# An RK4 scan on one core: three of four stages combined by TensorE in PSUM instead of by VectorE

## The chip, the core and the metric

The kernel runs on one core of one Trainium2 chip. Its engines each follow their own instruction stream, in order, and meet at semaphores: TensorE (PE in the profile, its weight loads PEld) multiplies, VectorE (DVE) and ScalarE (ACT) work element by element, GpSimd (POOL) does small preparations, SyncE (SP) starts transfers. The metric is the device time of one execution in microseconds, the median of several; lower is better.

## What is computed

The input passes a scan of 128 time steps of a coupled oscillator network, then an attention block, a second small attention and a feed-forward block. Only the scan is touched. One step is a classical Runge-Kutta step of fourth order for a state (q, p), each 8 batches by 256 neurons; it has four stages, and every stage needs a tanh of its state and a product with a 256x256 matrix:

```python
def _derivative(q, p, drive, coupling, bias):
    i_couple = jnp.tanh(q) @ coupling.T
    dq = q - q ** 3 / 3.0 - p + drive + i_couple + bias
    dp = EPSILON * (q + ALPHA - BETA * p)
    return (dq, dp)

def _rk4_step(q, p, drive, coupling, bias):
    dq1, dp1 = _derivative(q, p, drive, coupling, bias)
    dq2, dp2 = _derivative(q + 0.5 * DT * dq1, p + 0.5 * DT * dp1, drive, coupling, bias)
    dq3, dp3 = _derivative(q + 0.5 * DT * dq2, p + 0.5 * DT * dp2, drive, coupling, bias)
    dq4, dp4 = _derivative(q + DT * dq3, p + DT * dp3, drive, coupling, bias)
    q_next = q + DT / 6.0 * (dq1 + 2 * dq2 + 2 * dq3 + dq4)
    p_next = p + DT / 6.0 * (dp1 + 2 * dp2 + 2 * dp3 + dp4)
    return (jnp.clip(q_next, -CLAMP, CLAMP), jnp.clip(p_next, -CLAMP, CLAMP))
```

Stage 2 cannot begin before stage 1 has its derivative, step 2 not before step 1 is done: the scan is one chain of 512 stages.

## The kernel before

A state is one tile of 128 partitions by 16 columns (2 halves of 256 neurons, 8 batches). The semaphores and the order on each engine are written out by hand. In the code the stages are s = 0 to 3. The loop over `now` (1 to 128) stands three times, once in the ScalarE block, once in the VectorE block and once in the TensorE block.

One stage goes around four engines' stops:

- ScalarE: `tanh(s)` reads the state `q_act` from PSUM and writes `th`, also in PSUM (L446). Behind it stand `squared` (L449, the square that the cubic term needs) and `halved` (L452, a float16 copy of the state).
- VectorE: `low_tanh` (L675) subtracts from `th` a guess of the tanh (`hi23` or `hi41`, float16) that was worked out earlier; what is left, `th_lo`, is the correction. `cubic` (L680) makes `poly`, the linear and cubic term. For stages 1 to 3 one more instruction makes `base` from it.
- TensorE: before the correction is there, it has summed in one PSUM region (`summed`) the drive (high and low part), float16 corrections for q and p, eight products of the guess with the high and low half of the coupling matrix (`c_hi`, `c_lo`), and p in two parts; then it waits for `th_lo` and adds four products with it (L968, `product`). All of these are float16.
- VectorE: `combine` (L691) scales that sum and adds `base`, once into `q_act` for the next tanh and once into SBUF, `q[s]`, for everything else.

Between these VectorE does the bookkeeping of the step: sums for q and p (`q_sum`, `p_sum`, `p_next`), the clipping of both (`clipped`, L695: `trace` is the clipped q, `p1` the clipped p), the guesses of later states (`guess23`, `guess41`), and in 95 of the steps one 64-column piece of a weight split (`w_lo`, L717). ScalarE's `spread_p` (L456, L457) makes float16 and scaled copies of `p1` for the next step; it stands at the end of stage 3, ahead of the next step's `tanh(0)`. GpSimd prepares scaled identity matrices (`p_diag`, `diag`) before the scan and then idles until the scan is over.

The drive of later steps is split into a high and a low float16 part in chunks of 16 steps, on ScalarE (`drive_high`) and VectorE (`drive_low`).

Of the kernel before, what the change touches and what calls it, by code (L numbers as in the profile page):

```python
# [40 lines left out]
STEP = [0.5 * DT, 0.5 * DT, DT, DT / 6.0]  # L41
LINEAR = [1.0 + 0.5 * DT, 0.5 * DT, DT, 1.0 / 3.0 + DT / 6.0]
CUBIC = [0.5 * DT / 3.0, 0.5 * DT / 3.0, DT / 3.0, DT / 18.0]
# [15 lines left out]
UNITS = [1.0, -E2, -2.0 * E2, E2 * E2 * BETA, 2.0 * E2 * E2 * BETA]  # L59
PLUS, Q_ONCE, Q_TWICE, Q_BACK2, Q_BACK3 = range(len(UNITS))  # L60
P_UNITS = [-1.0, 1.0 - P_OF_P[0], 1.0 - P_OF_P[1], 1.0 - P_OF_P[2]]
MINUS, P_BACK1, P_BACK2, P_BACK3 = range(len(P_UNITS))


BOUNDS = [-CLAMP, CLAMP, -CLAMP + -P_SHIFT, CLAMP + -P_SHIFT, 0.5 * DT, -P_SHIFT]
LOW, HIGH, P_LOW, P_HIGH, HALF_STEP, P_START = range(len(UNITS), len(UNITS) + len(BOUNDS))
# [11 lines left out]
def fhn_attention_ffn(nc, x_feat, x_tok, cond_feat, cond_row, coupling_t, bias, wq_t, wk_t, wv_t,  # L78
                      wo, gamma, beta, wq2_t, wk2_t, wv2_e, wo2, w_gate_up_t, w_down_t, out):
    with ExitStack() as ctx:  # L80
# [3 lines left out]
        def sem(name):  # L84
# [43 lines left out]
        down_of = sb("down_of", [1, 4])  # L128
        down_by = sb("down_by", [1, 4])
        p_diag = sb("p_diag", [P, len(P_UNITS), P], F16)  # L130
# [3 lines left out]
        bias_d = sb("bias_d", [P, NC])  # L134
        xn = sb("xn", [P, B, N])
        d_hi, d_lo = [xn[:, i * 4:(i + 1) * 4, :].rearrange("p b n -> p (b n)").bitcast(F16)
                      .rearrange("p (t c) -> p t c", c=COLS) for i in range(2)]
        q = sb("q", [P, 4, COLS])
        q_half = sb("q_half", [P, 3, COLS], F16)
# [4 lines left out]
        p_hi = sb("p_hi", [P, 2, COLS], F16)  # L144
        p_lo = sb("p_lo", [P, 2, COLS], F16)
        p_kept = sb("p_kept", [P, COLS])
        p_sum1, p_sum2, p_sum3, p_next = [sb(n, [P, COLS]) for n in ("p_sum1", "p_sum2", "p_sum3", "p_next")]
        square = sb("square", [P, 4, COLS])
        q_sum1 = sb("q_sum1", [P, COLS])
        q_sum2 = sb("q_sum2", [P, COLS])  # L150
        x_step = sb("x_step", [P, COLS])
# [4 lines left out]
        base = sb("base", [P, 4, COLS])  # L156
        th = psum[:, 2, 0:COLS]
        q_act = psum[:, 3, 0:COLS]

        summed = psum[:, :, 0:COLS].rearrange("p (s b) n -> p s b n", s=2)[:, :, 0, :]  # L160
# [10 lines left out]
        resid = sb("resid", [P, B, N])  # L171
        stats = sb("stats", [P, B, 6])
# [74 lines left out]
        diag_first = sem("diag_first")  # L247
        diag_act = sem("diag_act")
        diag_pool = sem("diag_pool")
        p_diag_done = sem("p_diag_done")  # L250


        act_ready = [sem(f"act_ready{s}") for s in range(4)]
# [1029 lines left out]
```

## Time and profile before

| | us |
|---|---|
| median of 3 runs | 656.42 |
| lowest and highest | 653.63, 657.12 |
| the profiled execution | 655.39 |
| its span, first to last instruction | 653.6 |
| DVE busy | 560.2 (86%) |
| PE busy, PE weight loads | 472.7 (72%), 393.9 (60%) |
| ACT busy | 334.1 (51%) |

The instructions here are so small that most of their time is fixed: a 128x16 operation on VectorE lasts about 0.17 us, but the next one on the same engine can start about 0.09 us after it started. Busy shares count such overlapping instructions once. What matters in a chain of stages is therefore when an instruction starts after its input is there, and that is read from the timeline, row by row.

### The profile page before, as it was taken

To read this page: it belongs to the slowest core of one execution; us is meant where nothing else is said; L and a number is where in the kernel's file an instruction comes from. 1 tells how busy PE (TensorE), PEld (TensorE's weight loads), DVE (VectorE), ACT (ScalarE), POOL (GpSimd) and SP (SyncE) were. 2 spreads that over 40 slices of the span, in tenths; PEclk is the share of its full clock that TensorE was granted. 3 is DMA by queue.
4 is the path that set the end of the run, shared out by engine and by line. 5 is a ranking of instruction groups with operands and counts; after the bars stand their busy time and mean duration, and the time that the engine had idled before them with its cause. 6 is when DMAs were issued, how large, how long until landed. Compare 5 with 4: busy or idle time off the path is not lost.

```text
span 653.6 us, 26965 instructions
## 1 busy us (share of the span) xinstructions
PE 472.7 (72%) x9815; PEld 393.9 (60%) x9815; DVE 560.2 (86%) x4434; ACT 334.1 (51%) x2159; POOL 11.1 (2%) x34
## 2 busy tenths in 40 slices
PE   3667666766667676666666666667776667999997
PEld 3555555555555555555555555555555556777897
DVE  6988999989999899999999899989999897656476
ACT  4444554445555555555555555555555555345463
POOL 3000000000000000000000000000000003000000
PEclk9999999999999999999999999999999999998899
DMA  4000000000000111100000000000000000000001
GB/s 152 19 19 19 20 19 19 19 19 20 19 19 19 35 36 33 37 3 4 3 3 3 3 5 3 3 3 3 4 3 3 3 4 0 2 0 2 2 1 65
DMA packets 6501, 10.48 MB, mean 16 GB/s; under 512 B 1744, under 2 KB 3040, under 8 KB 6368
## 3 DMA queue, kind: packets, MB, share of 16 engines
q1 hardware_dynamic: 6368, 8.76, 4.4%
q8 instruction: 77, 1.26, 0.8%
q14 instruction: 56, 0.46, 0.2%
HBM read 7.70 MB, written 1.05 MB: 13 GB/s over the span
## 4 chain that ended last, share of the span: by engine, by line
DVE 70%; PE 19%; issue 7%; ACT 2%; DVEq 1%; DMA 0%
DVE psum L691 14%; DVE th_lo L675 9%; DVE q L691 6%; DVE poly L680 6%; PE psum L968 5%; DVE guess L670 5%; DVE trace L695 4%; DVE p_next L670 3%; DVE p_sum L670 3%; DVE p L695 3%; DVE back L670 3%; DVE w_lo L717 2%; PE psum L1173 2%; PE psum L1174 2%; PE psum L1175 2%
## 5 line engine op out<-in xcount | busy, mean ns | idle before, releaser
L968 PE MATMUL psum<-th_lo,c_hi 128*128 128x8 f16 x2048 | 137.9, 173 | 133.6 <-DVE th_lo L675 127.3
L968 PEld LDWEIGHTS psum<-th_lo,c_hi 128*128 128x128 f16 x2048 | 94.6, 107 | 180.1 <-DVE th_lo L675 162.5
L446 ACT ACTIVATE psum<-psum 128x16 f32<-128x16 f32 x512 | 86.0, 168 | 212.6 <-DVE psum L691 205.9
L975 PE MATMUL psum<-p_hi,p_diag 128*128 128x16 f16 x896 | 158.5, 177 | 31.1 <-DVE p_lo L685 31.1
L968 PE MATMUL psum<-hi,c_hi 128*128 128x8 f16 x2048 | 154.2, 168 | 0.0
L968 PE MATMUL psum<-hi,c_lo 128*128 128x8 f16 x2048 | 154.2, 168 | 0.0
L968 PEld LDWEIGHTS psum<-hi,c_lo 128*128 128x128 f16 x2048 | 121.7, 104 | 0.0
L968 PEld LDWEIGHTS psum<-hi,c_hi 128*128 128x128 f16 x2048 | 121.5, 104 | 0.0
L975 PEld LDWEIGHTS psum<-p_hi,p_diag 128*128 128x128 f16 x896 | 94.9, 106 | 41.9 <-DVE p_lo L685 41.9
L972 PE MATMUL psum<-xn,diag 128*128 128x16 f16 x1024 | 102.7, 174 | 3.0 <-DVE xn L661 3.0
L691 DVE SCALAR_TENSOR_TENSOR psum<-psum,base 128x16 f32<-128x16 f32 x384 | 70.0, 182 | 31.8 <-PE psum L968 1.0
L975 PE MATMUL psum<-p_lo,p_diag 128*128 128x16 f16 x512 | 89.2, 174 | 0.0
L675 DVE TENSOR_TENSOR th_lo<-psum,hi 128x16 f16<-128x16 f32 x512 | 88.3, 172 | 0.0
L972 PE MATMUL psum<-q_half,diag 128*128 128x16 f16 x640 | 83.1, 178 | 0.0
L972 PEld LDWEIGHTS psum<-xn,diag 128*128 128x128 f16 x1024 | 66.9, 104 | 3.1 <-DVE c_lo L649 3.1
L449 ACT ACTIVATE square<-psum 128x16 f32<-128x16 f32 x384 | 68.4, 178 | 0.0
L680 DVE SCALAR_TENSOR_TENSOR poly<-square,q 128x16 f32<-128x16 f32 x385 | 67.2, 175 | 0.0
L691 DVE SCALAR_TENSOR_TENSOR q<-psum,base 128x16 f32<-128x16 f32 x384 | 62.8, 163 | 0.4 <-issue 0.4
L972 PEld LDWEIGHTS psum<-q_half,diag 128*128 128x128 f16 x640 | 53.7, 104 | 4.1
L452 ACT ACTIVATE q_half<-q 128x16 f16<-128x16 f32 x257 | 55.8, 217 | 0.2
L975 PEld LDWEIGHTS psum<-p_lo,p_diag 128*128 128x128 f16 x512 | 54.8, 107 | 0.0
L456 ACT ACTIVATE p_hi<-p 128x16 f16<-128x16 f32 x128 | 27.6, 216 | 38.6 <-DVE p L695 35.6
(178 smaller groups left out, 1035.7 us busy)
## 6 DMA issues: line engine op xcount, KB each, us to landing
w_ffn<-in_w_gate_up_t SPq DMA_DIRECT2D x8, 256.0 KB, 2.8
w_ffn<-in_w_down_t SPq DMA_DIRECT2D x4, 256.0 KB, 3.0
xt<-in_x_tok SPq DMA_DIRECT2D x4, 256.0 KB, 3.2
hm<-in_cond_row SPq DMA_DIRECT2D x4, 256.0 KB, 3.6
out_y<-xt SPq DMA_DIRECT2D x8, 128.0 KB, 1.8
qtok<-in_x_feat SPq DMA_DIRECT2D x1, 896.0 KB, 4.8
ct<-in_coupling_t SPq DMA_DIRECT2D x1, 256.0 KB, 2.6
wqt<-in_wq_t SPq DMA_DIRECT2D x1, 256.0 KB, 5.0
```

What stands on the lines that cost most here:

```text
L446: nc.scalar.activation(th, q_act, ACT.Tanh, scale=down).then_inc(tanh_ready[s], 1)
L449: nc.scalar.activation(square[:, s, :], state, ACT.Square, scale=cubic[s]).then_inc(square_ready[s], 1)
L452: nc.scalar.activation(q_half[:, s, :], state, ACT.Copy, scale=down).then_inc(half_ready[s], 1)
L456: nc.scalar.activation(p_hi[:, now % 2, :], p1[:, :], ACT.Copy).then_inc(p_hi_ready, 1)
L670: return stt(out=dst, in0=a, scalar=scalar, in1=b, op0=ALU.mult, op1=op1)
L675: nc.vector.tensor_tensor(th_lo[:, :], th, hi[:, :], ALU.subtract).then_inc(lo_ready[s], 1)
L680: stt(out=poly[:, s, :], in0=square[:, s, :], scalar=LINEAR[s], in1=state, op0=ALU.subtract, op1=ALU.mult).then_inc(poly_ready[s], 1)
L691: stt(out=dst, in0=summed[:, s % 2, :], scalar=STEP[s], in1=rest, op0=ALU.mult, op1=ALU.add if s else ALU.subtract).then_inc(ready, 1)
L695: return stt(out=dst, in0=raw, scalar=unit[:, low:low + 1], in1=high[:, :], op0=ALU.max, op1=ALU.min)
L968: return mm(summed[:, s % 2, m * B:(m + 1) * B], part[:, k, m * P:(m + 1) * P], moving[:, k * B:(k + 1) * B], start=False, stop=stop)
L972: mm(summed[:, s % 2, :], diag[:, which, :], moving, start=start, stop=False)
L975: mm(summed[:, s % 2, :], p_diag[:, which, :], moving, start=False, stop=False)
```

## The change

The unit of the state is changed so that the product of the coupling matrix and the tanh is already an increment of the state (`c_hi` and `c_lo` hold half a step times the coupling, `c3_hi` and `c3_lo` a sixth of a step). The drive is no longer split in two; it is one float32 tile, `drive`.

- Each stage has a PSUM bank of its own, `state[0]` to `state[3]`.
- For stages 1, 2 and 3, TensorE adds everything: the eight products of the guess, a seed (`seed1`, `seed2` or `q_sum2`, float32, through an identity matrix), two float16 corrections, the four products with `th_lo`, and last `poly`, in float32 through minus the identity (`cubed`). `tanh` and `squared` of the next stage then read `state[s]` from PSUM.
- VectorE combines only stage 0, with `poly[0]`. That is now two instructions: `curve` from the square, and the product with the clipped q1 (`trace`), which is clipped straight from `state[3]`.
- New small VectorE instructions: `slope`, `seed1`, `seed2`, `q_less`, `r2_q`, `r3_q`. Gone are three `combine` pairs, three `base` and `p_lo`. `p_next` moves from ahead of `low_tanh(3)` to behind `cubic(3)`, and `slope` follows the clipping of p.
- GpSimd makes `c3` and `c3_lo` (512 columns each) before stage 3 of the first step, with a copy on ScalarE between them.

```diff
-            def combine(s, dst, ready):
-
-                rest = base[:, s, :] if s else poly[:, 0, :]
-                stt(out=dst, in0=summed[:, s % 2, :], scalar=STEP[s], in1=rest, op0=ALU.mult,
-                    op1=ALU.add if s else ALU.subtract).then_inc(ready, 1)
...
+            def sloped(now):
+                dve.wait_ge(p_ready, now)
+                if (now - 1) % FIRST == 0:
+                    dve.wait_ge(drive_done, 2 * ((now - 1) // FIRST) + 2)
+                axpy(slope[:, :], p1[:, :], -HALF_H, drive[:, now - 1, :]).then_inc(slope_ready, 1)
...
+                low_tanh(0, hi41, now)
+                dve.wait_ge(square_ready[0], now)
+                nc.vector.tensor_scalar(curve[:, :], square[:, 0, :], CUBE_LIMIT if now > 1 else NO_LIMIT, LINEAR[0],
+                                        ALU.min, ALU.subtract).then_inc(curve_ready, 1)
                 if now > 1:
...
+                    clipped(trace[:, now - 2, :], state[3], LOW, q_high).then_inc(clip_ready, 1)
...
+                nc.vector.tensor_tensor(poly[:, 0, :], curve[:, :], q1, ALU.mult).then_inc(poly_ready[0], 1)
+                dve.wait_ge(poly_ready[0], now)
+                dve.wait_ge(coupled[0], now)
+                nc.vector.tensor_tensor(q_act, state[0], poly[:, 0, :], ALU.subtract).then_inc(act_ready, 1)
...
+                low_tanh(3, hi41, now)
+                cubic(3, state[2], now)
                 if now < T:
...
+                    axpy(p_next[:, :], state[2], 2.0 * NEXT_Q[3], p_sum3[:, :]).then_inc(p_next_ready, 1)
+                    axpy(guess23[:, :], state[2], 4.0, back[:, :]).then_inc(guess23_ready, 1)
+                    dve.wait_ge(p_next_ready, now)
                     clipped(p1[:, :], p_next[:, :], P_LOW, p_high).then_inc(p_ready, 1)
...
+                    sloped(now + 1)
...
+            def cubed(s, now):
+                pe.wait_ge(poly_ready[s], now)
+                add(s, minus, poly[:, s, :], stop=True).then_inc(coupled[s], 1)
...
+                high_products(2, hi23)
+                pe.wait_ge(seed2_ready, now)
+                add(2, ident[:, :], seed2[:, :])
...
+                pe.wait_ge(q_16_ready[1], now)
+                add(2, diag[:, Q_HALF, :], q_16[:, 1, :])
+                add(2, diag[:, P_BACK2, :], p_now)
+                low_products(2, now)
+                cubed(2, now)
...
+                if now == 1:
+                    pe.wait_ge(c3_split, 1)
+                pe.wait_ge(hi41_ready, now + 1)
+                high_products(3, hi41)
...
+                act.wait_ge(coupled[2], now)
+                tanh(3, state[2])
+                squared(3, state[2])
...
+                    act.wait_ge(coupled[3], now - 1)
+                    tanh(0, state[3])
+                    squared(0, state[3])
...
+            nc.gpsimd.tensor_scalar(c3.rearrange("p k n -> p (k n)"), ct[:, :, :].rearrange("p k n -> p (k n)"),
+                                    unit[:, BY_SIXTH:BY_SIXTH + 1], None, ALU.mult).then_inc(c3_made, 1)
+            pool.wait_ge(c3_hi_done, 1)
+            nc.gpsimd.tensor_tensor(c3_lo, c3, c3_hi, ALU.subtract).then_inc(c3_split, 1)
```

Stage 2 on TensorE stood like this before (`xn` holds the drive's two parts, `q_half` and `p_hi` the corrections):

```order
L972 MATMUL psum<-xn,diag 128x16 x2
L972 MATMUL psum<-q_half,diag 128x16 [waits half_ready1]
L975 MATMUL psum<-p_hi,p_diag 128x16
L972 MATMUL psum<-q_half,diag 128x16
L968 MATMUL psum<-hi23,c_lo 128x8 x2
...
L975 MATMUL psum<-p_hi,p_diag 128x16
L975 MATMUL psum<-p_lo,p_diag 128x16
L968 MATMUL psum<-th_lo,c_hi 128x8 [waits lo_ready2]
L968 MATMUL psum<-th_lo,c_hi 128x8 x3
```

and stands like this now (`resid` as a weight is minus the identity here, stored in a tile that is free during the scan):

```order
L977 MATMUL psum<-hi23,c_lo 128x8 x2
...
L981 MATMUL psum<-seed2,ident 128x16 [waits seed2_ready]
L981 MATMUL psum<-q_16,diag 128x16 [waits q_16_ready1]
L981 MATMUL psum<-p_16,diag 128x16
L977 MATMUL psum<-th_lo,c_hi 128x8 [waits lo_ready2]
L977 MATMUL psum<-th_lo,c_hi 128x8 x3
L981 MATMUL psum<-poly,resid 128x16 [waits poly_ready2]
```

The last product of the stage is now one of `poly`, with a wait of its own, behind the four of `th_lo`.

The end of a step and the start of the next on VectorE, before:

```order
L670 SCALAR_TENSOR_TENSOR p_next<-q,p_sum 128x16 [waits q_ready3]
L675 TENSOR_TENSOR th_lo<-psum,hi 128x16 [waits tanh_ready3]
L680 SCALAR_TENSOR_TENSOR poly<-square,q 128x16 [waits square_ready3]
L695 SCALAR_TENSOR_TENSOR p<-p_next,unit,p_high 128x16 [waits p_next_ready]
L670 SCALAR_TENSOR_TENSOR base<-q_sum,poly 128x16 [waits poly_ready3]
```

and now, from `low_tanh(3)` to the combination of stage 0:

```order
L702 TENSOR_TENSOR th_lo<-psum,hi41 128x16 [waits tanh_ready3]
L707 SCALAR_TENSOR_TENSOR poly<-square,psum 128x16 [waits square_ready3]
L697 SCALAR_TENSOR_TENSOR p_next<-psum,p_sum3 128x16 [waits booked2]
L697 SCALAR_TENSOR_TENSOR guess23<-psum,back 128x16
L717 SCALAR_TENSOR_TENSOR p1<-p_next,unit,p_high 128x16 [waits p_next_ready]
L697 SCALAR_TENSOR_TENSOR slope<-p1,xn 128x16 [waits p_ready]
L702 TENSOR_TENSOR th_lo<-psum,hi41 128x16 [waits tanh_ready0]
L726 TENSOR_SCALAR curve<-square 128x16 [waits square_ready0]
L717 SCALAR_TENSOR_TENSOR trace<-psum,unit,q_high 128x16
L733 TENSOR_TENSOR x_step<-xn 128x16
L738 TENSOR_TENSOR poly<-curve,trace 128x16 [waits clip_ready]
L741 TENSOR_TENSOR psum<-psum,poly 128x16 [waits coupled0,poly_ready0]
```

The clipping of p stands two instructions further back from the stage's beginning than before, and `poly` of stage 0 comes behind the clipping of q.

VectorE behind the combination, now (`q` is q2, which goes to SBUF as before):

```order
L741 TENSOR_TENSOR psum<-psum,poly 128x16 [waits coupled0,poly_ready0]
L742 TENSOR_TENSOR q<-psum,poly 128x16
L743 TENSOR_TENSOR seed<-trace,slope 128x16
L697 SCALAR_TENSOR_TENSOR seed<-trace,slope 128x16
L702 TENSOR_TENSOR th_lo<-psum,hi 128x16 [waits tanh_ready1,q2_ready]
L707 SCALAR_TENSOR_TENSOR poly<-square,q 128x16 [waits square_ready1]
```

Before, the guess stood at the fourth place and waited for q2, and `th_lo` waited for the tanh alone; now `th_lo` is the first that waits for q2, so it has two waits.

ScalarE around the end of the step, now (`p_16` takes the place of `p_hi`, and the order of these rows is the old one; only the semaphores of the two tanh, the second and the last row but one, are others):

```order
L472 ACTIVATE q_16<-r3_q 128x16 [waits r3_ready]
L466 ACTIVATE psum<-psum 128x16 [waits coupled2]
L469 ACTIVATE square<-psum 128x16
L476 ACTIVATE p_16<-p1 128x16 [waits p_ready]
L477 ACTIVATE p_kept<-p1 128x16
L466 ACTIVATE psum<-psum 128x16 [waits coupled3]
L469 ACTIVATE square<-psum 128x16
```

The next step's tanh stands directly behind the two copies of `p1`, as before.

## Rows read from the trace of the kernel before

**Rows 1.** The page: busy time, share of the span and instructions of each engine.

```profile
PE 472.7 (72%) x9815; PEld 393.9 (60%) x9815; DVE 560.2 (86%) x4434; ACT 334.1 (51%) x2159; POOL 11.1 (2%) x34
```

**Rows 2.** The waits: who waited for whom, us, times, longest.

```profile
ACT psum L446 <- DVE psum L691: 205.9, 392, 1.0
```

**Rows 3.** Timeline, one turn from tanh to tanh: start, us, engine, instruction.

```profile
302.27 0.17 ACT L446 ACTIVATE psum<-psum 128x16 f32<-128x16 f32 x1 [0.66 <-DVE psum L691]
302.35 0.18 ACT L449 ACTIVATE square<-psum 128x16 f32<-128x16 f32 x1
302.47 0.17 DVE L675 TENSOR_TENSOR th_lo<-psum,hi 128x16 f16<-128x16 f32 x1
302.56 0.17 DVE L680 SCALAR_TENSOR_TENSOR poly<-square,q 128x16 f32<-128x16 f32 x1
302.69 0.19 PEld L968 LDWEIGHTS psum<-th_lo,c_hi 128*128 128x128 f16 x4 [0.44 <-DVE th_lo L675]
302.70 0.27 PE L968 MATMUL psum<-th_lo,c_hi 128*128 128x8 f16 x4 [0.35 <-DVE th_lo L675]
302.77 0.18 DVE L748 TENSOR_TENSOR base<-trace,poly 128x16 f32<-128x16 f32 x1
302.80 0.13 PEld L972 LDWEIGHTS psum<-xn,diag 128*128 128x128 f16 x2
303.08 0.18 DVE L691 SCALAR_TENSOR_TENSOR psum<-psum,base 128x16 f32<-128x16 f32 x1
303.29 0.17 ACT L446 ACTIVATE psum<-psum 128x16 f32<-128x16 f32 x1 [0.56 <-DVE psum L691]
```

**Rows 4.** Timeline, the end of that step and the start of the next.

```profile
303.37 0.17 DVE L670 SCALAR_TENSOR_TENSOR p_next<-q,p_sum 128x16 f32<-128x16 f32 x1
303.68 0.23 DVE L695 SCALAR_TENSOR_TENSOR p<-p_next,unit,p_high 128x16 f32<-128x16 f32 x1
303.94 0.21 ACT L456 ACTIVATE p_hi<-p 128x16 f16<-128x16 f32 x1 [0.24 <-DVE p L695]
304.06 0.20 ACT L457 ACTIVATE p_kept<-p 128x16 f32<-128x16 f32 x1
304.31 0.17 ACT L446 ACTIVATE psum<-psum 128x16 f32<-128x16 f32 x1
```

**Rows 5.** Timeline, the tanh of stages 0 and 1 of the same step.

```profile
300.20 0.17 ACT L446 ACTIVATE psum<-psum 128x16 f32<-128x16 f32 x1
301.24 0.17 ACT L446 ACTIVATE psum<-psum 128x16 f32<-128x16 f32 x1 [0.38 <-DVE psum L691]
```

**Rows 6.** Timeline behind the scan: four float32 products (eight weight loads), and their reader.

```profile
594.73 0.97 PEld L1153 LDWEIGHTS psum<-w_ffn,ext 128*128 128x128 f32 x8 [0.58 <-ACT ext L563]
595.85 0.25 DVE L899 TENSOR_SCALAR head_hi<-psum,r 128x32 fp32r<-128x32 f32 x1 [0.28 <-PE psum L1153]
```

**Rows 7.** Timeline: one float32 product by itself (two records), and its reader.

```profile
552.67 0.49 PE L1060 MATMUL psum<-wo_sb,ext 128*128 128x128 f32 x2
553.19 0.69 DVE L813 TENSOR_TENSOR sm<-psum,of_b 128x512 f32<-128x512 f32 x1
```

**Rows 8.** Timeline, ScalarE in the first step, and the tanh that opens the second.

```profile
8.41 0.20 ACT L457 ACTIVATE p_kept<-p 128x16 f32<-128x16 f32 x1
8.52 0.16 ACT L446 ACTIVATE psum<-psum 128x16 f32<-128x16 f32 x1
13.07 0.17 ACT L446 ACTIVATE psum<-psum 128x16 f32<-128x16 f32 x1
```

**Rows 9.** Groups: GpSimd's scalings and sums, ScalarE's copy, VectorE's chunk work.

```profile
L413 POOL TENSOR_SCALAR diag<-ident,unit x2: 654/1135/1616, 7.0 to 7.7; 128x128 f16<-128x128 f32 x2
L419 POOL TENSOR_TENSOR resid<-xt,qtok 128x512 f32<-128x512 f32 x4 | 5.0, 1280 | 534.2 <-ACT qtok L510 534.2
L602 ACT ACTIVATE hid_hi<-ex 128x512 fp32r<-128x512 f32 x16 | 10.1, 628 | 0.7 <-DVE ex L918 0.7
L661 DVE SCALAR_TENSOR_TENSOR xn<-qtok,bias_d,xn 128x128 f16<-128x128 f32 x16 | 5.4, 343 | 0.0
```

More of the change, by code:

```diff
@@ L155, in fhn_attention_ffn @@
         poly = sb("poly", [P, 4, COLS])
[L156 to L160, printed above, removed]
+        state = [psum[:, s, 0:COLS] for s in range(4)]
+        th = psum[:, 4, 0:COLS]
+        q_act = psum[:, 5, 0:COLS]
         hi23 = sb("hi23", [P, COLS], F16)
@@ L171, in fhn_attention_ffn @@
         resid = sb("resid", [P, B, N])
+        c3_hi, c3_lo = [resid[:, i, :].bitcast(F16).rearrange("p (k n) -> p k n", k=NC) for i in range(2)]
+        c3 = resid[:, 2:4, :]
+        minus, third = [resid[:, 4, i * P:(i + 1) * P] for i in range(2)]
         stats = sb("stats", [P, B, 6])
@@ L482, in _ @@
+                short(1, r2_q[:, :])
+                if now == 1:
+                    act.wait_ge(c3_made, 1)
+                    nc.scalar.activation(c3_hi, c3, ACT.Copy).then_inc(c3_hi_done, 1)
                 if chunk:
                     act.wait_ge(xf_in, 16)
-                    drive_high(chunk, 0)
-                tanh(2, now)
-                squared(2, q_act, now)
+                    driven(chunk, 0)
+                act.wait_ge(coupled[1], now)
+                tanh(2, state[1])
@@ new lines, in _ @@
+                dve.wait_ge(poly_ready[0], now)
+                dve.wait_ge(coupled[0], now)
+                nc.vector.tensor_tensor(q_act, state[0], poly[:, 0, :], ALU.subtract).then_inc(act_ready, 1)
+                nc.vector.tensor_tensor(q2[:, :], state[0], poly[:, 0, :], ALU.subtract).then_inc(q2_ready, 1)
+                nc.vector.tensor_tensor(seed1[:, :], q1, slope[:, :], ALU.add).then_inc(seed1_ready, 1)
+                axpy(seed2[:, :], q1, 0.5, slope[:, :]).then_inc(seed2_ready, 1)
@@ L761, in _ @@
-                dve.wait_ge(poly_ready[3], now)
-                axpy(base[:, 3, :], q_sum2[:, :], 1.0 / 3.0, poly[:, 3, :], ALU.subtract).then_inc(base_ready[3], 1)
-                if now < T:
-                    axpy(guess23[:, :], q4, 2.0, back[:, :]).then_inc(guess23_ready, 1)
-                if chunk:
-                    drive_low(chunk, 1)
-                dve.wait_ge(base_ready[3], now)
-                dve.wait_ge(coupled[3], now)
-                combine(3, q_act, act_ready[0])
-                combine(3, q[:, 0, :], q_ready[0])
@@ L774, in _ @@
+            dve.wait_ge(coupled[3], T)
+            clipped(trace[:, T - 1, :], state[3], LOW, q_high).then_inc(clip_ready, 1)
             dve.wait_ge(w_hi_done, SPLIT_STEPS)
@@ L1026, in _, with product, add, high_products @@
-            pe.wait_ge(clip_ready, T + 1)
+            def product(s, m, k, part, moving, start=False, stop=False):
+                return mm(state[s][:, m * B:(m + 1) * B], part[:, k, m * P:(m + 1) * P], moving[:, k * B:(k + 1) * B],
+                          start=start, stop=stop)
+            def add(s, weights, moving, stop=False):
+                return mm(state[s], weights, moving, start=False, stop=stop)
+            def high_products(s, hi):
+                high, low = (c3_hi, c3_lo) if s == 3 else (c_hi, c_lo)
+                for m in range(NC):
+                    for part, k in ((low, 1), (low, 0), (high, 1), (high, 0)):
+                        product(s, m, k, part, hi, start=m == 0 and part is low and k == 1)
@@ new lines, in low_products @@
+            def low_products(s, now):
+                pe.wait_ge(lo_ready[s], now)
+                for m in range(NC):
+                    for k in range(NC):
+                        last = product(s, m, k, c3_hi if s == 3 else c_hi, th_lo, stop=s == 0 and m == k == NC - 1)
+                return last
+            def cubed(s, now):
+                pe.wait_ge(poly_ready[s], now)
+                add(s, minus, poly[:, s, :], stop=True).then_inc(coupled[s], 1)
+            pe.wait_ge(hi41_ready, 1)
```

363 lines of the change are left out of this document (163 added, 200 removed).

## The prediction

> **What bounds the kernel now.** I read the page first: VectorE is busy 86% of the span, TensorE 72%, ScalarE 51% [rows 1]. That looks like one engine at its limit, so that every instruction taken from VectorE would be time gained. The view of waits corrects this: ScalarE's tanh waits 205.9 us in all for VectorE's combine [rows 2], and the engines take turns. So I went to the timeline and read one turn [rows 3]. Seen from the start of the tanh at 302.27: the square runs from +0.08 to +0.26; `th_lo` starts at +0.20, `poly` at +0.29; TensorE's first load with `th_lo` starts at +0.42, and the load behind its four products at +0.53. The four products end at +0.70, the combine starts at +0.81, and the next tanh at +1.02. `base` ended at 302.95, 0.13 before the combine, so VectorE has room here and TensorE's sum decides. A stage is a loop of latencies, and what counts is which latency goes and which comes. A step, tanh(0) to tanh(0), takes 304.31 - 300.20 = 4.11 [rows 4, 5], of which stage 0 takes 1.04 [rows 5] and the others 1.02 or 1.03 each.
>
> Handovers cost the same nearly everywhere: 0.03 to 0.04 from the end of an instruction to its reader on VectorE or ScalarE (`poly` ends at 302.73, `base` starts at 302.77; the combine ends at 303.26, the tanh starts at 303.29) and 0.05 to a weight load (`th_lo` ends at 302.64, the load starts at 302.69) [rows 3]. VectorE issues an instruction 0.09 behind the one before it (302.47, 302.56), before that has ended.
>
> **Stage 2: a combine goes, a float32 product comes.** `th_lo` and its four products stay, so the next load can start at +0.53 as now. `poly` ends at 0.29 + 0.17 = +0.46, its load could start at +0.51: both sides arrive together, and the load of `cubed` starts at +0.53. What a small float32 product costs from first load to reader is not in the scan before, which is all float16. The nearest rows are four products of 32 columns behind the scan [rows 6]: eight loads, two for each product, spaced (0.97 - 0.19) / 7 = 0.11, and 1.12 from the first load to the reader; without the six loads of the first three products that is 0.45. A product of 128 columns by itself took 553.19 - 552.67 = 0.52 [rows 7]. Between the two lie 0.07 for 96 columns, so I take 0.44 for 16 columns. The next tanh starts at 0.53 + 0.44 = +0.97 in place of +1.02: the combine and its handover, 0.21, are gone, but two float32 loads and the longer way of the product give back all except 0.05. The bounds: 0.52 for the product, +1.05; or only one more load of the float16 kind, 0.03 (four of them fill 302.69 to 302.80), on top of the +0.81 at which the sum is readable now, +0.84.
>
> The Trainium skill, "TensorE: Matmul & The Clock Gate", section "Step-by-step: what each phase is for", has a rule that speaks for a cheaper product: TensorE may pull a weight load ahead of products that still run. By it the first load of `minus`, which never changes, would be over when `poly` comes, and the stage would take +0.86. The trace has the load itself as the waiting instruction, 0.44 idle before it, with weights that do not change either [rows 3]; the sum goes by the row.
>
> **Stage 1: the same, and a second wait.** `th_lo` now waits for two semaphores, the tanh's and q2's. What that costs shows at the combine, which has two waits: it starts 303.08 - 302.97 = 0.11 behind the end of the products [rows 3], while a reader with one wait starts 0.03 behind the end of its product (552.67 + 0.49 = 553.16, then 553.19) [rows 7]. So I add 0.07 between tanh and `th_lo`, with nothing as the lower bound: 0.97 + 0.07 = +1.04. The seed's two float32 loads stand ahead of the `th_lo` products and are released by `seed1`, two issues behind the combine; they end at about +0.45 and hide in that delay (without it they would cost 0.02).
>
> **Stage 3: an old queue becomes a wait.** By the sum of stage 2 its state is complete at +0.97. But ScalarE works in order, and ahead of `tanh(0)` stand the two copies of `p1`. Before, `p_next` started at +0.08 in the stage (303.37 - 303.29), its clip at +0.39, the copies at +0.65 and +0.77, and the tanh at +1.02 was held by the combine alone [rows 4]. Now `p_next` stands one issue behind `poly`: 0.29 + 0.09 = +0.38, ends at +0.55; the clip runs from +0.59 to +0.82 (0.23 long); the first copy starts at +0.85, the second 0.12 later at +0.97, and an unhindered tanh 0.11 behind that (8.41 to 8.52) [rows 4, 8]: +1.08. So `tanh(0)` comes 0.11 after its state, behind copies that it doesn't need. `slope` ends at 0.82 + 0.04 + 0.17 = +1.03 and its two loads (0.22) are over at about +1.30, before the products with the next `th_lo` at 1.08 + 0.42 = +1.50, which hide them; without that cover they would cost 0.22.
>
> **Stage 0.** VectorE still combines, but `poly[0]` needs three things in a row after the square: `curve` at +0.29, the clip of q one issue later (0.38 to 0.61), the product `poly[0]` (0.65 to 0.82). The combine follows at +0.86, while TensorE's sum would allow +0.81. With its 0.18 and the handover the next tanh is at +1.07, against 1.04.
>
> **What VectorE gains.** It loses three combine pairs, three `base` and `p_lo` and gets six small instructions, `curve` and the split `poly[0]`; none of this holds a tanh in the sum above, so I count it at nothing. The cover is thin in stage 1: from `poly` at +0.36 eight issues of 0.09 reach +1.08, the piece of the weight split adds one issue or two, to +1.17 or +1.26, and `th_lo` of stage 2 is due at 1.04 + 0.20 = +1.24. If it is gone, each issue more costs 0.09 a step.
>
> **The sum.** 1.07 + 1.04 + 0.97 + 1.08 = 4.16 against 4.11: 0.05 more in each of 127 steps, 6.4 us. The first step now waits for `c3_lo`: GpSimd does two scalings of 0.65 to 1.62, one of 512 columns (at least the 1.28 of a sum of that size, at most four times 1.62), ScalarE a copy of 0.63, GpSimd a sum of 1.28 [rows 9]. They can begin at about 6.4 us, so they end between 10.9 and 18; the products of stage 3 stood about 1.1 before 13.07, the second step's tanh [rows 8]. That is between nothing and 6; I take +1, for short scalings. The 14 `drive_low` of 0.34 in the loop are gone [rows 9]: between 0 and -4.8; their ScalarE halves stay and have a tanh behind them, so I take -1. The last clip comes without a combine: -0.3. On the profiled execution: 655.39 + 6.4 + 1 - 1 - 0.3 = 661.5. That execution is 1.0 under the median of 656.42, so I forecast 662.5.
>
> **Rivals.** (1) *Faster: the float32 product is cheaper*, in that the first load of `minus` in `cubed` goes ahead of the wait. Stages 1 and 2 lose 0.11 each, stage 3 stays at its queue: 3.94, -0.17 x 127 = -22, so 634. The change gains from a product under 0.41 on. For it: weights that never change. Against it: the wait sits on the load [rows 3]. 8%. (2) *No change: the second wait is free.* 4.09, -0.02 x 127 = -2.5, so 653.6. For it: it is read from two different readers. 20%, with all that lies as near to 656.42. (3) *Faster: the copies don't hold tanh(0)*, and the second wait is free too: 3.98 in all, -0.13 x 127 = -17, so 639; with the second wait as forecast 4.05, so 648.5. Against it: every link of the p chain has its row [rows 3, 4, 8]. 11%. (4) *Slower: the product costs 0.52*, as by itself [rows 7], since it stands between float16 loads and no row shows such a change of type: stages 1 and 2 grow by 0.08, stage 3 is 0.53 + 0.52 = 1.05 and stays behind the copies. +0.16 x 127 = +20 more, so 683. 13%. That the change doesn't do what it says is no rival: the order on the engines is written out.
>
> **How the numbers follow.** 48% are left for the forecast, 660 to 669. The range leaves out (1), a part of (3) and half of (4): 645 to 678. A difference under 0.5% (3.3 us) can't be told from none. Faster by more: 0.19, rivals 1 and 3; within: 0.20; slower: 0.48 + 0.13 = 0.61.
>
> **What would show it.** VectorE's busy share falls and the span does not. The distances between tanh rows are about 1.07, 1.04, 0.97 and 1.08. TensorE's loads for `poly` come in pairs 0.11 apart, with the next tanh 0.44 behind the first. `tanh(0)` starts 0.11 behind `p_kept`, and ScalarE's wait at that place is for `p1`. VectorE's combine follows `poly[0]`. I would be wrong if `tanh(0)` starts well after `p_kept`, if the tanh follows the load for `poly` by 0.34 or 0.52, or if `th_lo` of stage 1 starts 0.20 behind its tanh.

## The result: slower by 15%, and the profile after

| | before | after |
|---|---|---|
| median, us | 656.26 (4 runs, 653.63 to 657.12) | 754.84 (4 runs, 754.76 to 757.02) |
| ratio, 95% interval | | 1.152 (1.148 to 1.156) |
| span of the profiled execution | 653.6 | 753.0 |
| a step, tanh(0) to tanh(0), median | 4.12 | 4.93 |

The forecast was 662.5 with a range of 645 to 678. The direction was right, the size was wrong by 92 us.

The page of the kernel after: busy times, the granted-clock row of the 40 slices, and the chain that ended last by engine.

```profile
PE 693.1 (92%) x9303; PEld 664.8 (88%) x9303; DVE 500.2 (66%) x4034; ACT 358.4 (48%) x2159; POOL 12.2 (2%) x36
PEclk9999999999999999999999999999999999999999
PE 74%; DVE 19%; ACT 4%; issue 2%; DMA 0%; POOL 0%; DVEq 0%; ACTq 0%
L981 PE MATMUL psum<-poly,resid 128*128 128x16 f32 x768 | 225.6, 374 | 0.0
L702 DVE TENSOR_TENSOR th_lo<-psum,hi 128x16 f16<-128x16 f32 x512 | 89.6, 175 | 198.5 <-ACT psum L466 190.4
```

Compared with [rows 1], VectorE fell from 86% to 66% and TensorE rose from 72% to 92%, with fewer instructions than before (9303 for 9815). The costliest group is new: 384 float32 products of `poly` (two records each). TensorE has no idle time ahead of them (0.0 in the last column), while VectorE idles 198 us for the next tanh.

The view of waits of the kernel after (who waited for whom, total us, times, longest); the first two lines answer to [rows 2].

```profile
DVE th_lo L702 <- ACT psum L466: 190.4, 383, 0.7
ACT psum L466 <- PE psum L981: 110.2, 249, 0.5
```

The tanh of three stages no longer waits for VectorE's combine. It waits for TensorE.

The timeline of the kernel after, one step: the tanh (L466) of stages 0 to 3 and the next step's; behind the second tanh `th_lo` and the load for `poly` of stage 1, between the third and the fourth TensorE's weight loads of stage 2. It answers to [rows 3 to 5].

```profile
302.20 0.17 ACT L466 ACTIVATE psum<-psum 128x16 f32<-128x16 f32 x1
303.26 0.17 ACT L466 ACTIVATE psum<-psum 128x16 f32<-128x16 f32 x1 [0.21 <-DVE psum L741]
...
303.54 0.17 DVE L702 TENSOR_TENSOR th_lo<-psum,hi 128x16 f16<-128x16 f32 x1
...
304.02 0.50 PEld L981 LDWEIGHTS psum<-poly,resid 128*128 128x128 f32 x2
...
304.66 0.50 PEld L981 LDWEIGHTS psum<-seed,ident 128*128 128x128 f32 x2
304.67 0.17 ACT L466 ACTIVATE psum<-psum 128x16 f32<-128x16 f32 x1 [0.54 <-PE psum L981]
304.90 0.29 PEld L981 LDWEIGHTS psum<-q,diag 128*128 128x128 f16 x1
305.11 0.10 PEld L981 LDWEIGHTS psum<-p,diag 128*128 128x128 f16 x1
305.14 0.18 PEld L977 LDWEIGHTS psum<-th_lo,c_hi 128*128 128x128 f16 x4
305.25 0.50 PEld L981 LDWEIGHTS psum<-poly,resid 128*128 128x128 f32 x2
305.49 0.48 PEld L977 LDWEIGHTS psum<-hi,resid 128*128 128x128 f16 x8
305.89 0.50 PEld L981 LDWEIGHTS psum<-q_sum,resid 128*128 128x128 f32 x2
305.89 0.17 ACT L466 ACTIVATE psum<-psum 128x16 f32<-128x16 f32 x1 [0.35 <-PE psum L981]
...
307.12 0.17 ACT L466 ACTIVATE psum<-psum 128x16 f32<-128x16 f32 x1
```

The stages are 303.26 - 302.20 = 1.06, 1.41, 1.22 and 1.23, in all 4.92. From the first load of the seed to the load for `p` behind it pass 305.11 - 304.66 = 0.45, of which `q`'s float16 product is 0.03: a float32 product, which is two records, holds TensorE for 0.42 to 0.43, twice what two loads at the spacing of [rows 6] would take (2 x 0.11 = 0.22). From the first load for `poly` to the next tanh pass 305.89 - 305.25 = 0.64, where the forecast had 0.44. And in this stage TensorE does not pause: 14 float16 products at 0.027 and two float32 products at 0.427 make 1.23, the length of the stage.

### The profile page after: what moved, and what is told of

The parts are those of the page before. It is cut to its first block, busy times and chain, and to the rows that moved or that the text cites. A ratio compares the mean times of both kernels' runs of the same rounds, so it can differ in the third digit from the quotient of the medians.

```text
span 753.0 us, 25297 instructions
## 1 busy us (share of the span) xinstructions
PE 693.1 (92%) x9303; PEld 664.8 (88%) x9303; DVE 500.2 (66%) x4034; ACT 358.4 (48%) x2159; POOL 12.2 (2%) x36
## 4 chain that ended last, share of the span: by engine, by line
PE 74%; DVE 19%; ACT 4%; issue 2%; DMA 0%; POOL 0%; DVEq 0%; ACTq 0%
PE psum L981 50%; PE psum L977 12%; DVE psum L741 3%; ACT psum L466 3%; DVE th_lo L702 3%; DVE trace L717 2%; DVE poly L738 2%; DVE seed L743 2%; DVE curve L726 2%; PE psum L1195 2%; PE psum L1197 2%; PE psum L1196 2%; DVE x_step L733 1%; DVE q L742 1%; PE psum L1210 1%
## 5 line engine op out<-in xcount | busy, mean ns | idle before, releaser
L981 PE MATMUL psum<-poly,resid 128*128 128x16 f32 x768 | 225.6, 374 | 0.0
L981 PEld LDWEIGHTS psum<-poly,resid 128*128 128x128 f32 x768 | 193.2, 312 | 0.1
L981 PE MATMUL psum<-seed,ident 128*128 128x16 f32 x512 | 153.1, 379 | 42.8 <-DVE seed L743 42.8
L981 PEld LDWEIGHTS psum<-seed,ident 128*128 128x128 f32 x512 | 128.5, 311 | 54.0 <-DVE seed L743 54.0
L466 ACT ACTIVATE psum<-psum 128x16 f32<-128x16 f32 x511 | 85.8, 168 | 145.9 <-PE psum L981 110.2
L981 PEld LDWEIGHTS psum<-q,diag 128*128 128x128 f16 x384 | 111.8, 291 | 0.0
L981 PE MATMUL psum<-slope,ident 128*128 128x16 f32 x256 | 75.2, 374 | 0.7 <-DVE slope L697 0.7
L981 PE MATMUL psum<-q_sum,resid 128*128 128x16 f32 x256 | 75.2, 374 | 0.0
L981 PE MATMUL psum<-q,diag 128*128 128x16 f16 x384 | 66.8, 174 | 0.0
L981 PE MATMUL psum<-p,diag 128*128 128x16 f16 x384 | 66.8, 174 | 0.0
L981 PEld LDWEIGHTS psum<-slope,ident 128*128 128x128 f32 x256 | 64.4, 311 | 0.8 <-DVE slope L697 0.8
```

Source lines behind the costliest of these rows:

```text
L466: nc.scalar.activation(th, of, ACT.Tanh, scale=down_of_stage[s]).then_inc(tanh_ready[s], 1)
L981: return mm(state[s], weights, moving, start=False, stop=stop)
```

## The experiments

Each run below is one execution, except the last, which has four.

### Is it the float32 products? Three runs that make them float16

The theory after this reading: the loss is the price of float32 products, in two ways, as latency behind `poly` and as occupancy that pushes the products with `th_lo` back. The rivals: the new waits and the longer list as such; or the latency alone. The first run makes only the three cubics float16.

```diff
-                stt(out=poly[:, s, :], in0=square[:, s, :], scalar=LINEAR[s], in1=of, op0=ALU.subtract,
+                stt(out=(poly_16 if s in (1, 2, 3) else poly)[:, s, :], in0=square[:, s, :], scalar=LINEAR[s], in1=of, op0=ALU.subtract,
...
-                add(s, minus, poly[:, s, :], stop=True).then_inc(coupled[s], 1)
+                if s in (1, 2, 3):
+                    add(s, minus_16[:, :], poly_16[:, s, :], stop=True).then_inc(coupled[s], 1)
```

> Leaves precision out: the cubic terms of stages 1, 2 and 3 are rounded to float16 before TensorE adds them, so `cubed` is one float16 product of 16 columns in place of a float32 one (two loads and two matmuls); order and waits are those of the changed kernel. Both theories say that the float32 products of the scan cost 0.43 us of TensorE each where the prediction had 0.22. If so, the tanh should follow the load for the cubic by about 0.25 in place of 0.65, stage 1 should take about 1.0 (1.41 in the changed kernel), stage 2 about 0.83 to 0.9 (1.23), stage 3 falls on its queue of p copies, 1.08 (1.23), stage 0 stays at 1.07: a step of 3.95 to 4.05 and a program of 630 to 645. The third theory, that the loss is not in these products but in the new waits and in TensorE's longer list as such, would leave it above 720.

Measured: 636.1, beside 656.8 for the kernel before on the same chip. The timeline of this run, the tanh of stages 1, 2, 3, the second copy of `p1`, and the next step's first two:

```profile
300.24 0.17 ACT L468 ACTIVATE psum<-psum 128x16 f32<-128x16 f32 x1 [0.21 <-DVE psum L743]
301.23 0.17 ACT L468 ACTIVATE psum<-psum 128x16 f32<-128x16 f32 x1
302.06 0.17 ACT L468 ACTIVATE psum<-psum 128x16 f32<-128x16 f32 x1
303.04 0.20 ACT L479 ACTIVATE p_kept<-p 128x16 f32<-128x16 f32 x1
303.14 0.16 ACT L468 ACTIVATE psum<-psum 128x16 f32<-128x16 f32 x1
304.21 0.17 ACT L468 ACTIVATE psum<-psum 128x16 f32<-128x16 f32 x1 [0.21 <-DVE psum L743]
```

Stage 1 takes 0.99, stage 2 0.83, stage 3 1.08, stage 0 1.07. Three products of seven, with nothing moved, give back 755 - 636 = 119 us, so it is the products and not the waits. In stage 3 the tanh now starts 0.10 behind the second copy of `p1`: the queue that the prediction put there exists, and decides once the state is complete in time.

The second run makes the slope and the two seeds float16 as well, the third these three alone:

```diff
-        slope = sb("slope", [P, COLS])
-        seed1 = sb("seed1", [P, COLS])
-        seed2 = sb("seed2", [P, COLS])
+        slope = sb("slope", [P, COLS], F16)
+        seed1 = sb("seed1", [P, COLS], F16)
+        seed2 = sb("seed2", [P, COLS], F16)
...
-                add(1, ident[:, :], seed1[:, :])
+                add(1, ident_16[:, :], seed1[:, :])
```

> Leaves precision out: beside the three cubics the slope and the two seeds are float16 too, so that of seven float32 products in a step only that with the third of q_sum2 is left. If the price of float32 products is all, the seeds of stages 1 and 2 no longer push the products with th_lo back: stage 0 1.07, stage 1 about 0.85 to 0.95, stage 2 about 0.80 to 0.85, stage 3 held by the queue of p copies at 1.08: a step of 3.8 to 3.95, 612 to 630 in all, 10 to 25 under the run with float16 cubics alone. If the seeds were hidden, as the prediction had it, this run equals that one. If TensorE's float32 work was not the cause, both stay above 720.

> Leaves precision out: the slope and the two seeds are rounded to float16, the three cubics and the third of q_sum2 stay float32. It is the other half of the run with six float16 products. Occupancy theory (in stages 1 to 3 TensorE is full: 14 float16 products at 0.027 and two float32 ones at 0.427 make 1.23): stage 1 loses its seed's push and ends 0.65 behind the load of its cubic at about +0.60, 1.25; stage 2 has only one float32 product left, 0.83 of work, and is again a loop of latencies, 0.53 + 0.65 = 1.18; stage 3 keeps both and stays at 1.23. Step 1.07 + 1.25 + 1.18 + 1.23 = 4.73, some 730 in all. If the seeds were hidden, as the prediction had it, the time stays at 755; if only occupancy counted, stage 2 would fall to 1.0 or less and the time to 700 or less.

Measured: 626.8 with six float16 products, 731.87 with the slope and the seeds alone. In the first, by the medians of its tanh rows, stage 1 fell to 0.84, but stage 2 is 0.80 only in steps without a piece of the weight split and 0.90 in the others, which is why it lies at the upper end of what was expected. The timeline of the run with float16 seeds, TensorE's loads of stage 2 from its `th_lo` on, and the tanh of stages 2 and 3:

```profile
302.44 0.17 ACT L468 ACTIVATE psum<-psum 128x16 f32<-128x16 f32 x1 [0.39 <-PE psum L983]
302.87 0.19 PEld L979 LDWEIGHTS psum<-th_lo,c_hi 128*128 128x128 f16 x4 [0.28 <-DVE th_lo L704]
302.98 0.50 PEld L983 LDWEIGHTS psum<-poly,resid 128*128 128x128 f32 x2
303.62 0.17 ACT L468 ACTIVATE psum<-psum 128x16 f32<-128x16 f32 x1 [0.31 <-PE psum L983]
```

Here TensorE waits 0.28 for `th_lo` again; it is not full. The load for `poly` stands at +0.54, where the prediction had put it (+0.53), and the tanh comes 0.64 later, not 0.44. So the latency alone costs a stage 0.2, and the seeds (with the slope), which the prediction called hidden, cost 755 - 732 = 23 us: stage 1 falls from 1.41 to 1.25 and stage 2 from 1.23 to 1.19. The load of `th_lo`'s first product uses weights that never change, and it is the load that waits. The Trainium skill, "TensorE: Matmul & The Clock Gate", section "Step-by-step: what each phase is for", lets a weight load go ahead of running products; no run here shows it across a semaphore, and the prediction's rival (1) rested on it.

### Why 0.43 and not 0.22? The clock

What [rows 6] show is real: behind the scan a float32 load is 0.11 after the one before it. In the scan a record of a float32 product takes 0.21 of TensorE. Two theories were open. **Clock:** TensorE stands at its lower level in the scan, though the granted-clock row shows full speed there in both kernels. **Change of type:** a float32 load between float16 ones costs twice at any clock. A float16 product of 512 columns (`HALF` is 512), put into each stage ahead of the wait for `th_lo` and twelve times into the first step, tells them apart; its sum goes to a bank that nobody needs.

```diff
+            def filler(cols):
+                mm(psum[:, 6, 0:cols], c_hi[:, 0, 0:P], c_hi[:, :, :].rearrange("p k n -> p (k n)")[:, 0:cols],
+                   start=True, stop=True)
...
+                filler(512)
                 low_products(1, now)
...
                 if now == 1:
+                    for _ in range(12):
+                        filler(HALF)
                     pe.wait_ge(c3_split, 1)
```

> The changed kernel with its computation whole, plus one float16 product of 512 columns in each stage, put before the wait for th_lo, and twelve of them in the first step; their sum goes to a bank that nobody reads before it is overwritten. Clock theory (the float32 loads are 0.2135 apart because TensorE stands at its lower level in the scan, whatever the granted-clock row says; the rows behind the prediction, 0.109, were taken at the higher one): the fillers raise the level, the spacing of the float32 loads falls to about 0.11, a filler takes about 0.22, and the step falls from 4.93 to 4.2 to 4.4: 665 to 690 in all. Rival, change of type (a float32 load between float16 loads costs 0.21 at any clock): the spacing stays 0.21, the fillers come on top of a full TensorE, 0.2 to 0.4 in each of stages 1 to 3: above 820.

Measured: 967.09. The number is the rival's, the trace is not. The level did rise, in the burst, and fell again 7 us later; so the same instructions stand in one trace at both levels. First the rows of two stretches of this run (us, busy us and count of PE, PEld, DVE, ACT, POOL, then the granted clock, DMA share and GB/s), then its timeline: a stage's last loads and the next tanh, at the higher level and at the lower.

```profile
16.40:23.20 6.80, 6.18 (x96) 4.71 (x95) 2.76 (x27) 2.38 (x15) 0.00 (x0) 1.00 0.01 4
23.30:60.00 36.70, 34.99 (x407) 28.40 (x404) 18.54 (x166) 12.43 (x84) 0.00 (x0) 0.50 0.06 16
```

```profile
18.66 0.30 PEld L981 LDWEIGHTS psum<-poly,resid 128*128 128x128 f32 x2
18.79 0.18 PEld L977 LDWEIGHTS psum<-hi,c_lo 128*128 128x128 f16 x1
19.09 0.17 ACT L466 ACTIVATE psum<-psum 128x16 f32<-128x16 f32 x1 [3.44 <-PE psum L981]
...
23.22 0.50 PEld L981 LDWEIGHTS psum<-poly,resid 128*128 128x128 f32 x2
23.46 0.29 PEld L977 LDWEIGHTS psum<-hi,c_lo 128*128 128x128 f16 x1
23.87 0.17 ACT L466 ACTIVATE psum<-psum 128x16 f32<-128x16 f32 x1
```

At 1.00 (2.4 GHz) the two loads take 0.30 and the tanh follows the first by 19.09 - 18.66 = 0.43: the prediction's 0.44. At 0.50 (1.2 GHz) the same pair takes 0.50 and the tanh follows by 0.65: what the changed kernel shows everywhere in its scan. Float16 stands on both sides of the pair in both cases, so the change of type is out. The one step that stands at the higher level nearly whole (to 23.2), tanh(0) at 19.09 to tanh(0) at 23.87, takes 4.78, less than the 4.92 without fillers; at the lower level it is 6.58.

That leaves the row of the changed kernel, which says 1.00 where the durations say 0.50. The next run keeps its scan exactly and has the burst alone.

```diff
                 if now == 1:
+                    for _ in range(12):
+                        filler(HALF)
                     pe.wait_ge(c3_split, 1)
```

> The changed kernel with its computation and its scan whole, and only the burst of twelve float16 products of 512 columns in the first step, so that the granted-clock row gets its records early, as in the run with fillers. Clock theory: the level rises in the burst, falls a few us behind it, and the row shows 0.50 through the rest of the scan, where it shows 1.00 for the changed kernel; everything else, the spacing of 0.2135, the step of 4.93, stays as in the changed kernel, and the time is 755 to 762. Rival (the scan of the changed kernel stands at the higher level, as its row says, and only the fillers pulled the clock down): the row stays at 1.00 in the scan with the spacing still 0.2135.

Measured: 759.25. The same stretch of the scan, first of the kernel after, then of this run:

```profile
300.00:330.00 30.00, 28.06 (x417) 27.54 (x417) 20.41 (x185) 14.28 (x99) 0.00 (x0) 1.00 0.13 37
```

```profile
PEclk9555555555555555555555555555555555799999
300.00:330.00 30.00, 28.07 (x418) 27.55 (x414) 20.34 (x182) 14.38 (x98) 0.00 (x0) 0.50 0.13 37
```

The busy times agree within 0.1 us; only the clock differs, 1.00 against 0.50. So ahead of the first change of the level the clock row is no reading: it shows full speed from the first instruction on. The run with one filler has the same in small: ahead of its burst the row reads 1.00, and the pair for `poly` at 13.82 takes 0.50. The Trainium skill has both halves, in "TensorE: Matmul & The Clock Gate": the section "What's actually happening" gives the lower level as the state that an idle engine starts from, and "Seeing it yourself" warns that the recorded clock events were seen to be unreliable. These runs agree with both: the pair takes 0.50 before the burst and 0.30 behind it, and one scan reads 1.00 and 0.50.

The trace of before held the answer too. Two groups of it, float32 transposes, which are products with the identity of 128 columns (busy us, mean ns of one), first of 541.8 to 544.8 right behind the scan, then of 545 to 552:

```profile
L1029 PE MATMUL psum<-ident,trace 128*128 128x128 f32 x15 | 3.4, 422 | 0.7 <-DVE trace L695 0.7
L1051 PE MATMUL psum<-ident,xn 128*128 128x128 f32 x15 | 2.6, 302 | 1.0 <-DVE xn L798 1.0
```

The clock reads 1.00 in both stretches, and the same form takes 422 ns in one and 302 ns in the other. The engine came out of the scan at the lower level and rose in the float32 work behind it, where [rows 6, 7] were read.

Does the kernel before notice the level? It has no float32 product in the scan. It got the same fillers, ahead of its wait for `lo_ready`, and eight at the start.

```diff
+            for _ in range(8):
+                filler(HALF)
             for now in range(1, T + 1):
...
+                    filler(512)
                     pe.wait_ge(lo_ready[s], now)
```

> The kernel before with its computation whole, plus the same product of 512 columns in each stage before the wait for th_lo and eight at the start. It has no float32 product in the scan. Clock theory: the level rises here too, and what depends on it shows: the time from the load of the last product to the combine falls (0.28 at 302.80 to 303.08 before), which could give 0.05 to 0.1 a stage, so 610 to 656. If the level does not matter to float16 products of 16 columns, as their spacing of 0.027 at either level suggests, the time is 654 to 660. Rival, change of type: the clock is not low, the fillers run in idle time: 654 to 660 as well; if the level stays low and a filler takes 0.43 it reaches over the arrival of th_lo, and the time rises by up to 0.15 a stage, to 730.

Measured: 683.66. Again one trace has both levels: four tanh from 13.02 on stand at the higher one (it holds from 12.8 to 16.2), the others at the lower.

```profile
13.02 0.17 ACT L446 ACTIVATE psum<-psum 128x16 f32<-128x16 f32 x1 [3.47 <-DVE psum L691]
14.03 0.17 ACT L446 ACTIVATE psum<-psum 128x16 f32<-128x16 f32 x1 [0.65 <-DVE psum L691]
15.04 0.17 ACT L446 ACTIVATE psum<-psum 128x16 f32<-128x16 f32 x1 [0.55 <-DVE psum L691]
...
302.36 0.17 ACT L446 ACTIVATE psum<-psum 128x16 f32<-128x16 f32 x1 [0.66 <-DVE psum L691]
303.39 0.17 ACT L446 ACTIVATE psum<-psum 128x16 f32<-128x16 f32 x1 [0.56 <-DVE psum L691]
```

A stage takes 1.01 at the higher level and 1.03 at the lower: 0.02 for the kernel before, 0.21 for one float32 product of the kernel after. That is why the scan of before, read alone, gave no sign. (In stage 0 the filler itself held `th_lo`'s products back: by the medians 1.25 for 1.04 without it, and 0.21 x 127 is the 27 us.)

Can the level be kept up? Two fillers of 512 columns in each stage in place of one:

```diff
+                filler(512)
+                filler(512)
                 low_products(1, now)
```

> The changed kernel, its computation whole, with the burst and two fillers of 512 columns in each stage in place of one. The question is whether the higher level can be bought inside this scan. If the level holds, a stage's TensorE work is 14 x 0.025 + 4 x 0.109 + 2 x 0.216 = 1.22, about as long as now without fillers, so the time is 730 to 780 and the float32 loads are 0.109 apart. If it falls all the same, the fillers cost 0.427 each: stages of 1.65 to 2.1 and 1100 or more in all.

Measured: 1162.73. The level held from 20.3 to 64.7 us and then fell for the rest of the scan. Its stretches:

```profile
50.00:60.00 10.00, 9.40 (x153) 7.42 (x152) 6.25 (x57) 4.31 (x30) 0.00 (x0) 1.00 0.10 28
75.00:100.00 25.00, 24.14 (x230) 17.26 (x231) 9.83 (x89) 6.76 (x47) 0.00 (x0) 0.50 0.04 12
```

and the tanh of stage 2 in two steps that follow each other, at the higher level:

```profile
40.23 0.17 ACT L466 ACTIVATE psum<-psum 128x16 f32<-128x16 f32 x1 [0.55 <-PE psum L981]
45.34 0.17 ACT L466 ACTIVATE psum<-psum 128x16 f32<-128x16 f32 x1 [0.24 <-PE psum L981]
```

Even there a step takes 5.11, more than the 4.92 without fillers at the lower level: two fillers, which held the level for a while, cost more than it gives, and one (4.78 above) did not hold it. After the fall a step is 8.29, from the tanh rows of this run. The steps ahead of the fall are alike, so why it fell at 64.7 and not before stays open. No run has the scan without fillers at the higher level, so whether the forecast's 4.16 would have come out there is not shown.

### What comes next behind the products: the queue of the copies

With the six float16 products, ScalarE's two copies of `p1` were moved from ahead of `tanh(0)` to behind the tanh that makes `hi23`.

```diff
                     nc.scalar.activation(hi23[:, :], guess23[:, :], ACT.Tanh, scale=down).then_inc(hi23_ready, 1)
+                    spread_p(now)
                     act.wait_ge(clip_ready, now - 1)
...
-                if now < T:
-                    spread_p(now + 1)
```

> The run with six float16 products (slope, two seeds, three cubics rounded to float16), and ScalarE's two copies of p1 moved from ahead of tanh(0) to behind the tanh that makes hi23, ahead of the copy of q. Prediction's step on stage 3: tanh(0) stands in a queue behind copies that it doesn't need; with float16 cubics that queue decides, stage 3 is 1.085. If so, stage 3 falls to 0.80 to 0.85 as stage 2, while the copies fit behind the square and hi23 (0.35 to 0.60 in stage 0), so the others stay: a step of 3.60 to 3.70 and 590 to 600. If VectorE is what holds stage 3 (its clip of p1 and the slope stand ahead of the next th_lo), stage 3 falls but stage 0 grows by as much: 615 to 627.

Measured: 588.82, 38 us under the run without the move and a little below the 590 to 600 expected. Stage 3 fell from 1.085 to 0.826, the others kept their length; a step is 0.262 shorter, which is 33 us. The rest lies mostly behind the scan, where the clock row has the lower level for 17 us in the run without the move and for 3.4 in this one. Then two VectorE instructions of stage 1 went to stage 2:

```diff
-                if now < T:
-                    nc.vector.tensor_tensor(back[:, :], x_step[:, :], q2[:, :], ALU.subtract)
-                if piece > 0:
...
                 axpy(r3_q[:, :], r2_q[:, :], -BACK, state[1]).then_inc(r3_ready, 1)
+                if now < T:
+                    nc.vector.tensor_tensor(back[:, :], x_step[:, :], q2[:, :], ALU.subtract)
+                if piece > 0:
...
                 axpy(p_sum3[:, :], state[1], NEXT_Q[2], p_sum2[:, :]).then_inc(booked[2], 1)
```

> The run before this one, and on VectorE two instructions of stage 1 that nobody waits for there (`back`, and the piece of the weight split) moved into stage 2, ahead of p_sum3. In the run with six float16 products stage 2 is 0.80 in the steps without a piece and 0.90 in those with one, since th_lo of stage 2 stands behind ten issues. If VectorE's queue is the reason, stage 2 becomes 0.80 or a little less in all steps: 8 to 12 less than the run with late copies, 580 to 592. If something else holds stage 2 or the move only pushes stage 3, the two runs are the same within 3. This is also the candidate for a kernel that is faster than both.

Measured: 581.02 (580.13 to 582.38, 4 runs), a ratio to the kernel before of 0.887 (0.884 to 0.889). It is the fastest of all, 11% under the kernel before, at the price of six operands in float16. The chain and the busy times of its page, and the tanh of one step (stage 3, then 0, 1, 2, 3) from its timeline:

```profile
PE 474.2 (82%) x8535; PEld 404.0 (70%) x8535; DVE 498.4 (86%) x4034; ACT 329.3 (57%) x2159; POOL 13.8 (2%) x39
DVE 69%; PE 16%; ACT 8%; issue 5%; DMA 0%; DVEq 0%; ACTq 0%; POOL 0%
```

```profile
311.05 0.17 ACT L468 ACTIVATE psum<-psum 128x16 f32<-128x16 f32 x1
311.87 0.17 ACT L468 ACTIVATE psum<-psum 128x16 f32<-128x16 f32 x1 [0.42 <-PE psum L982]
312.93 0.17 ACT L468 ACTIVATE psum<-psum 128x16 f32<-128x16 f32 x1 [0.21 <-DVE psum L742]
313.78 0.17 ACT L468 ACTIVATE psum<-psum 128x16 f32<-128x16 f32 x1
314.58 0.17 ACT L468 ACTIVATE psum<-psum 128x16 f32<-128x16 f32 x1
```

Stages of 0.82 (stage 3), 1.06, 0.85 and 0.80. Now VectorE has 69% of the chain, and stage 0, the only one that it still combines, is the longest. The idea of the change, adding in PSUM instead of combining on VectorE, is worth 0.2 a stage where the added products are float16 and nothing else stands in the queue.

## Why the prediction was wrong

**The step that failed** is the price of the `cubed` product, 0.44 from first load to reader, taken from [rows 6] with [rows 7] as the upper bound of 0.52. It measured 0.64 to 0.65. The rows were right for their stretch and were carried to another stretch in which TensorE runs at half that clock. The upper bound of the product, 0.52, came from a stretch at the higher level too, so the truth lay outside it. Rival (4) had the right side and the place, "no row shows such a change of type", with 683; its mechanism was not the one, and its price came from the same level. That "slower" came out is luck in good part: the forecast's 6 us came from the queue in stage 3, the links of stage 0 and the second wait, while in stage 2 it had the product in place of the combine as a gain of 0.05, and there the stage lost 0.2.

**A second step fell with it:** the seed's two loads, which "hide in that delay". At 0.427 a product they run from +0.18 to beyond the arrival of `th_lo`, and the load for `poly` in stage 1 stands at 304.02 - 303.26 = +0.76 where the sum had +0.60. The prediction gave a cover for VectorE's instructions but never added up TensorE's own time in a stage; at 0.22 a product it would have been 0.82, which fits, and at 0.427 it is 1.23, the whole stage.

**The account,** against the sum of 1.07, 1.04, 0.97 and 1.08:

| stage | forecast | measured | latency of the product | pushed back by the seed (`q_sum2` in stage 3) |
|---|---|---|---|---|
| 0 | 1.07 | 1.06 | no such product | |
| 1 | 1.04 | 1.41 | 0.21 | 0.16 |
| 2 | 0.97 | 1.22 | 0.21 | 0.05 |
| 3 | 1.08 | 1.23 | 0.21, of which 0.11 hides behind the copies | 0.05 |

Together 0.76 a step (the stages measured as rounded here: 4.92 - 4.16), 97 us in 127 steps. The forecast missed by 92; most of the difference is that single long steps became rarer (17 steps more than 0.1 above the median before, 7 after, counted over the tanh rows: 5.5 and 2.1 us in all). The split of stages 1 and 2 is tested, by the runs with float16 cubics and with float16 seeds; the 0.05 of stage 3 is read from one timeline.

**What held.** Stage 0's three links on VectorE gave 1.06 for 1.07. The two copies of `p1` end the queue at the forecast times (+0.85 and +0.97 in stage 3 of the kernel after, 301.83 and 301.95 behind a tanh at 300.98); there the tanh came 0.25 later, held by TensorE, and in the run with float16 cubics it stood 0.10 behind them as forecast. The second wait costs `th_lo` what was said: in stage 1 it starts 303.54 - 303.26 = 0.28 behind its tanh, where [rows 3] have 0.20, and the other stages of the kernel after, with one wait, 0.20 too. It is no price of every second wait: the combination of stage 0, which has two as well, starts at 303.05, 0.04 behind the end of `poly[0]`, the later of its two. The start was forecast at 1 more, for the wait for `c3_lo`, and cost 1.2, but that is luck: the wait made stage 3 of the first step 0.26 longer, and the other 0.96 is a first tanh at 9.48 for 8.52, behind the first two pieces of the drive on ScalarE, which start at 8.67 for 4.66 and which the sum did not have. VectorE's busy share fell and the span did not, as the last part said. Of the signs of an error given there, the first one came, a `tanh(0)` well behind `p_kept` (0.25 for 0.11); a tanh 0.34 or 0.52 behind the load did not reach far enough.

## What to carry to other kernels

A duration belongs to the clock at which it was measured: before a price from one stretch goes into the sum of another, find one form of instruction that stands in both and compare its duration, whatever the clock row says. In this scan small float16 products hide the level (0.027 apart at the lower, 0.025 at the higher) and float32 ones show it (0.43 and 0.22 of TensorE), so a change that brings float32 products into such a scan must be priced at the lower level. And when work is moved to an engine that looks idle, add up that engine's time per stage, latency and occupancy apart, before calling any of it hidden.

## What was not expected of the hardware

- The granted-clock row shows 1.00 before the level has first changed: 1.00 and 0.50 for the same scan with the same durations, without and with a burst in its first step.
- TensorE stood at the lower level through a scan in which it is busy nearly all the time by the profile: 28.07 us of 300 to 330, at 0.50, in the run with the burst alone.
- A float16 product of 8 columns is followed by the next after 0.027 at the lower level and 0.025 at the higher; the second record of a float32 product starts 0.213 and 0.112 behind the first (TensorE's rows of the run with two fillers). The Trainium skill, "TensorE: Matmul & The Clock Gate", section "Weight-path perf modes — Fast Weight Load (FWL) and DoubleRow", has the fast load for types other than FP32 alone. These spacings agree as far as they go: float32 is the slow one at either level.
- With two fillers a stage the higher level held 44 us and fell without a change in the work that the rows show.
